# Attention in a stored-key kernel: a new order of steps within each batch's slot

### What is the reference?

```python
def _L1_xattn_ref(q, k, v, mask, wq_w, wq_b, wk_w, wk_b, wv_w, wv_b, wo_w, wo_b):
    ...
    def proj(x, w, b):
        y = x @ w.T + b
        return y.reshape(B, S, H, D_K).transpose(0, 2, 1, 3)
    Q = proj(q, wq_w, wq_b)
    K = proj(k, wk_w, wk_b)
    V = proj(v, wv_w, wv_b)
    scores = jnp.einsum('bhqd,bhkd->bhqk', Q, K) / jnp.sqrt(jnp.float32(D_K))
    scores = jnp.where(mask == 0, jnp.float32(1e-09), scores)
    attn = jax.nn.softmax(scores, axis=-1)
    out = jnp.einsum('bhqk,bhkd->bhqd', attn, V)
    out = out.transpose(0, 2, 1, 3).reshape(B, S, H * D_K)
    return out @ wo_w.T + wo_b
...
x = x + _L1_xattn_ref(_layernorm(x, axis=-1), ctx_1024, ctx_1024, mask_1x1xSxS2_ik1, ...)
```

### Which lines change?

No operation is added, removed or resized. Three of the steps are cut in two (the query and key transposes on TensorE, the high parts of query and key on ScalarE, the query and key biases on VectorE, and VectorE's masking is parted from the row maximum), and the lists of steps of TensorE, ScalarE and VectorE get a new order. On VectorE the key bias, the value bias and the input's low part are now done two batches ahead, the normalisation three. On TensorE the query transposes stand ahead of the transposes of the first half's probabilities, and the second half's value products stand last.

```diff
--- before.py
+++ after.py
@@ -1205,12 +1205,14 @@
                     mm = nc.tensor.matmul(out, a_lo, wT_hi[:, 0, c, :], start=False, stop=(c == DC - 1))
                 mm.then_inc(s_q[p], 1)
 
-            def front_transposes(m, p, i):
+            def query_transposes(m, p, i):
                 this(pe, s_ql, m, p)
                 for c in range(HC):
                     mm = nc.tensor.transpose(front[0][:].bitcast(F16)[:, c * P:(c + 1) * P],
                                              q_parts[:, 2 * c:2 * c + 2].rearrange("p h k d -> p (h k d)"), ident16[:])
                 mm.then_inc(s_qt[p], 1)
+
+            def key_transposes(m, p, i):
                 this(pe, s_kl, m, p)
 
                 last(pe, s_kT, m, p)
@@ -1269,16 +1271,17 @@
 
             def slot(on):
                 on(scores, 0, 0)
+                on(front_products, 1)
                 on(prob_transposes, -1, 1)
                 on(out_transposes, -2)
-                on(front_products, 1)
                 on(value_products, -1, 0)
                 on(scores, 0, 1)
+                on(query_transposes, 1)
+                on(out_product, -2)
                 on(prob_transposes, 0, 0)
-                on(out_product, -2)
-                on(front_transposes, 1)
+                on(front_in, 2)
+                on(key_transposes, 1)
                 on(value_products, -1, 1)
-                on(front_in, 2)
 
             slots(pe, slot)
 
@@ -1304,10 +1307,12 @@
                 this(act, s_tp, m, p)
                 A.activation(inT_hi[:].rearrange("p c t -> p (c t)"), front[0][:, 0:D], ACT.Copy).then_inc(s_th[p], 1)
 
-            def front_high(m, p, i):
+            def query_high(m, p, i):
                 this(act, s_q32, m, p)
                 q2 = q32[:].rearrange("p (h d) -> p h d", h=H).unsqueeze(2).to_broadcast([P, H, 2, DK])
                 A.activation(q_parts[:, :, 0:2, :], q2, ACT.Copy).then_inc(s_qh[p], 1)
+
+            def key_high(m, p, i):
                 this(act, s_k32, m, p)
                 k2 = k32[:].rearrange("p (h d) -> p h d", h=H).unsqueeze(2).to_broadcast([P, H, 2, DK])
                 A.activation(k_parts[:, :, 0:4:2, :], k2, ACT.Copy).then_inc(s_kh[p], 1)
@@ -1334,13 +1339,14 @@
                 A.activation(oT_hi[:].rearrange("p c t -> p (c t)"), oT_ps[:, 0:D], ACT.Copy).then_inc(s_oh[p], 1)
 
             def slot(on):
-                on(front_in, 1)
                 on(prob_copy, -1, 1)
+                on(query_high, 1)
                 on(out_high, -2)
-                on(front_high, 1)
                 on(exps, 0, 0)
+                on(key_high, 1)
+                on(query_copy, 1)
                 on(prob_copy, 0, 0)
-                on(query_copy, 1)
+                on(front_in, 2)
                 on(key_copy, 1)
                 on(exps, 0, 1)
 
@@ -1412,13 +1418,16 @@
                 V.tensor_tensor(inT_lo[:].rearrange("p c t -> p (c t)"), front[0][:, 0:D],
                                 inT_hi[:].rearrange("p c t -> p (c t)"), ALU.subtract).then_inc(s_tl[p], 1)
 
-            def front_bias(m, p, i):
+            def query_bias(m, p, i):
                 this(dve, s_q, m, p)
 
-                last(dve, s_kl, m, p)
                 last(dve, s_ql, m, p)
                 V.scalar_tensor_tensor(q32[:], front[0][:, 0:D], 1 / QS, biases[:, 0, :], ALU.mult, ALU.add).then_inc(s_q32[p], 1)
+
+            def key_bias(m, p, i):
                 dve.wait_ge(s_c[p], 16 * (m + 1))
+
+                last(dve, s_kl, m, p)
                 V.tensor_tensor(k32[:], kv_in[p][:, 0:D], biases[:, 1, :], ALU.add).then_inc(s_k32[p], 1)
 
             def value_bias(m, p, i):
@@ -1434,11 +1443,13 @@
 
             wide = [P, HC, P]
 
-            def softmax_top(m, p, i, r):
+            def softmax_mask(m, p, i, r):
                 this(dve, s_s[r], m, p)
                 dve.sem_inc(s_go)
                 V.copy_predicated(S[:, r], masked[:].unsqueeze(1).to_broadcast(wide),
                                   tiny[:].unsqueeze(1).to_broadcast(wide)).then_inc(s_mask[r][p], 1)
+
+            def softmax_top(m, p, i, r):
                 this(dve, s_mask[r], m, p)
                 V.tensor_reduce(top[:, r * HC:(r + 1) * HC], S[:, r], AX_X, ALU.max).then_inc(s_top[r][p], 1)
 
@@ -1473,16 +1484,19 @@
                 V.scalar_tensor_tensor(row, oT_ps[:, D:2 * D], 1 / WEIGHT_SCALE, row, ALU.mult, ALU.add).then_inc(s_done[p], 1)
 
             def slot(on):
-                on(front_low, 1)
-                on(normalise, 2)
+                on(softmax_mask, 0, 0)
+                on(query_bias, 1)
                 on(softmax_top, 0, 0)
-                on(front_bias, 1)
                 on(softmax_shift, 0, 0)
                 on(out_low, -2)
-                on(value_bias, 1)
+                on(value_bias, 2)
+                on(softmax_mask, 0, 1)
                 on(softmax_top, 0, 1)
                 on(finish, -2)
                 on(softmax_shift, 0, 1)
+                on(key_bias, 2)
+                on(front_low, 2)
+                on(normalise, 3)
                 on(divide, -1)
                 on(row_statistics, -3)
```

### What does the profiler show before the change?

The page is one execution under the profiler, slowest core; times in us unless marked ns, Lnnn a source line. Parts: engine busy times, 40 slices in busy tenths (PEclk is TensorE's granted clock), DMA queues, the critical chain, the costliest instruction groups (busy, mean ns, idle before and its releaser), DMA issues. The chain is left out here.

```text
span 1655.3 us, 31801 instructions
## 1 busy us (share of the span) xinstructions
PE 1325.4 (80%) x10494; PEld 1078.6 (65%) x10495; DVE 1189.2 (72%) x2040; ACT 849.1 (51%) x1282; POOL 505.1 (31%) x491
## 2 busy tenths in 40 slices
PE   6989999999999539999357888888889499760087
PEld 3469888888898317988346777777878344220076
DVE  3869865566555487975288888888887576998844
ACT  4856533333333225643045555565554466987654
POOL 3235755555543113553222332222224000000000
PEclk9999999999999769999757888788786599995599
DMA  9878523322232556832330000000000100336211
GB/s 324 294 240 230 121 50 51 51 48 45 48 51 27 167 165 185 248 53 34 77 123 13 20 25 19 19 19 19 19 20 1 39 0 1 140 128 241 101 45 58
DMA packets 108871, 147.32 MB, mean 89 GB/s; under 512 B 17136, under 2 KB 84720, under 8 KB 106992
## 3 DMA queue, kind: packets, MB, share of 16 engines
q1 hardware_dynamic: 87280, 116.31, 21.3%
q0 software_dynamic: 21504, 29.83, 10.7%
HBM read 92.62 MB, written 53.49 MB: 88 GB/s over the span
## 5 line engine op out<-in xcount | busy, mean ns | idle before, releaser
L734 ACT ACTIVATE top_x_all<-top_h_ps,top_b1T 128x256 f32<-128x256 f32 x448 | 184.5, 475 | 300.2 <-PE top_h_ps L580 290.9
L578 PE MATMUL top_h_ps<-top_xT_hi,top_w_hi 128*128 128x256 f16 x896 | 244.8, 273 | 2.0 <-issue 2.0
L580 PE MATMUL top_h_ps<-top_xT_hi,top_w_lo 128*128 128x256 f16 x896 | 244.7, 273 | 0.4 <-issue 0.4
L579 PE MATMUL top_h_ps<-top_xT_lo,top_w_hi 128*128 128x256 f16 x896 | 244.7, 273 | 0.3 <-issue 0.3
L596 PE MATMUL top_y_ps<-top_w_hi,top_x_all 128*128 x896 | 244.2, 273 | 0.0
L598 PE MATMUL top_y_ps<-top_w_hi,top_x_all 128*128 x896 | 244.2, 273 | 0.0
L597 PE MATMUL top_y_ps<-top_w_lo,top_x_all 128*128 x896 | 244.2, 273 | 0.0
L931 DVE CAST top_x_all<-top_x_all 128x512 f16<-128x512 f32 x224 | 97.4, 435 | 151.4 <-ACT top_x_all L734 147.8
L933 DVE TENSOR_TENSOR top_x_all<-top_x_all 128x512 f16<-128x512 f32 x224 | 155.6, 695 | 7.7
L387 POOL DMA_INDIRECT x_sum<-top_x_all,top_row_of_slot x56 | 94.6, 1689 | 177.6 <-DVE top_x_all L945 159.5
L1236 PE MATMUL attn_S<-attn_ident,attn_prob 128*128 128x128 f32 x512 | 92.8, 340 | 65.0 <-ACT attn_prob L1326 65.0
(11 more groups left out here) (321 smaller groups left out, 3241.4 us busy)
## 6 DMA issues: line engine op xcount, KB each, us to landing
top_staged<-in_L_xattn_W SPq DMA_DIRECT2D x32, 512.0 KB
top_staged<-in_L_ffn_w SPq DMA_DIRECT2D x32, 512.0 KB
up_raw<-ffn_u_all SPq DMA_DIRECT2D x48, 256.0 KB, 2.1
ffn_yT<-up_raw SPq DMA_DIRECT2D x12, 1024.0 KB, 4.8
kv_rows<-top_w_lo SPq DMA_DIRECT2D x32, 256.0 KB, 4.0
attn_kv_in<-kv_rows SPq DMA_DIRECT2D x32, 256.0 KB, 2.6
top_w_lo<-in_ctx SPq DMA_DIRECT2D x4, 1024.0 KB, 10.4
top_x_all<-in_x SPq DMA_DIRECT2D x4, 1024.0 KB, 12.0
```

Of the source, the lines that this page charges most:

```text
L578: nc.tensor.matmul(out, hi, xT_hi[p][:, c, :], start=(c == 0), stop=False)
L579: nc.tensor.matmul(out, hi, xT_lo[p][:, c, :], start=False, stop=False)
L580: last = nc.tensor.matmul(out, lo, xT_hi[p][:, c, :], start=False, stop=(c == DC - 1))
L734: last = nc.scalar.activation(h32[:, fc * R:(fc + 1) * R], h_ps[:, b, q * R:(q + 1) * R], ACT.Relu, bias=b1T[:, bass.ds(e * FC + fc, 1)], ...
```

### How long did it take before?

| | |
|---|---|
| median of 3 runs | 1655.54 us (1653.73 to 1659.61) |
| profiled execution, its own time | 1657.05 us |
| span of its profile | 1655.3 us, mean granted TensorE clock 0.874 |
| busy share of the span: PE, DVE, ACT, POOL | 80%, 72%, 51%, 31% |
| in 1120 to 1180 us (inside attention): busy PE, DVE, ACT, POOL | 50.69, 51.55, 34.48, 18.96 us of 60 |
| granted clock in the six 60 us windows from 880 to 1240 us | 0.84, 0.87, 0.78, 0.81, 0.83, 0.77 |

### Did it help?

Faster: a run takes 4.9% less time than it did.

The changed kernel takes 1573.43 us (1572.07 to 1577.15) against 1655.35 us, a ratio of 0.9505 with a 95% interval of 0.9481 to 0.9529.

A forecast was written before the change was run, and what follows sets the result against it. Attention was taken as bound by a loop through VectorE, ScalarE and TensorE: (13.64 - 12.2) x 31 slots = 45 us, less a few for a longer start and end, about 42 us. Forecast 1614 us, range 1592 to 1642 us.

The forecast's parts named there:

- The loop: In attention, VectorE to the first exponential, ScalarE, TensorE's tail, then VectorE again set the 13.64 us slot; both sides cut.
- The division and the statistics: In attention, claimed to leave VectorE's path to the first exponential and follow the second half; no size of their own.
- present clock of about 0.82: In attention, TensorE's busy time was put at 11.5 us per slot, less if fewer pauses let the clock rise.
- VectorE's floor: In attention, what VectorE must do per batch: 13.64 - 1.67 = 11.97 us, less other small waits.
- predicted slot of 12.2 us: Attention's new time per batch, down from 13.64 us, with some handovers between VectorE and TensorE still exposed.
- The mask copy: In attention, one VectorE copy of two takes 2.19 us beside GpSimd, mean 1.71; possible second gain, given no size.
- The rival way: TensorE's query transposes wait for ScalarE and GpSimd, holding up everything behind: slot 14.0 us, time 1667 us; slower 0.08.

### Why was the prediction right in direction and too small by half?

**The main cause.** The larger part of the 82 us, about 47, is time that TensorE no longer loses at half speed. A slot, the time from one batch's division to the next, took 13.64 us in the mean in the kernel before and 11.46 us where the granted clock was 1.00; in the changed kernel these were 10.99 and 10.32 us. So at full clock the new order is worth 35 us in 31 slots, and 47 us are left to the stretches in which TensorE ran at 1.2 GHz in place of 2.4 GHz. That such stretches cost this much was shown without any change of order: ten useless products put into TensorE's pause raised the attention's mean granted clock from 0.82 to 0.95 and brought the time from 1659.4 to 1609.0 us, 50 us less. The split is not exact. The clock of the changed kernel's steady slots is 0.93, below the filled kernel's 0.96, and the new order also loses less at nearly the same clock (a slot of 11.2 us at 0.85, against 13.1 us at 0.87 in the old order); how the 47 us divide between a higher clock and a smaller loss at a low one was not measured. The rest is the order itself. With the clock raised by the useless products, and GpSimd held back so that it no longer slows VectorE's mask copy, the old order took 1600.7 us, and only the new order goes on to 1573.4 us.

**The loop was read rightly in the main.** The prediction said that VectorE, ScalarE's exponential and TensorE's tail (from the transposes of the first half's probabilities to the value products) formed a loop which the change shortens on both sides. VectorE's wait for value products fell from 53.4 to 12.3 us and TensorE's wait for exponentials ahead of the probability transposes from 65.0 to 1.6 us. Each side has its price: a slot of the changed kernel at full clock took 10.32 us, one with three VectorE steps put back and TensorE's pause filled took 11.07 us, and the one slot near full clock (0.98) with TensorE's query transposes and output product put back took 11.59 us. One item was misread. The division and the statistics were counted among what leaves VectorE's path, but in the new list, as in the old, they stand last in the slot, ahead of the next slot's mask copies. What left the path is the input's low part, the normalisation and the key bias, about 0.4 us each.

**The first step that failed: the clock was taken as given.** The prediction costed TensorE at the present clock of about 0.82 and let a higher one stand as an unpriced remark. Yet the trace of the kernel before held the price: one steady slot at 1.00 took 11.46 us, others at 0.87 and 0.75 took 13.1 and 13.9 us. A row of slot length beside granted clock would have shown 2.2 us per slot between the mean slot and the full-clock one, more than the whole 1.4 us that was forecast. A lower clock also goes with the loss of the whole gain when either half of the change is taken out. With the three VectorE steps put back the kernel took 1658.7 us, nearly every slot at a clock of 0.75; with TensorE's tail put back it took 1665.9 us, with slots at 0.60 to 0.98. At or near full clock these cost 0.75 and 1.27 us per slot, 23 and 39 us; the kernels lost 85 and 92 us. In the first of them useless products in TensorE's pause brought the time down to 1616.2 us, half of the loss; for the second, where the 39 us rest on one slot, the clock's share was not tested.

**The second: VectorE's floor was mis-sized.** It was set at 13.64 - 1.67 = 11.97 us. That figure still held 0.97 us in which one of the two mask copies stood behind GpSimd, and other waits of VectorE. In the changed kernel VectorE is busy 10.2 us in a full-clock slot, and that slot takes 10.32 us. So the predicted slot of 12.2 us was above what the engines needed; 10.99 us was measured, and the difference of 1.2 us over 31 slots is 37 of the 40 us by which the forecast missed. Both steps share in it: ten of the 24 steady slots still ran at about 0.85, little above the old clock, and took 11.2 to 11.3 us, a microsecond below the forecast slot; the other 14, at 1.00, took 10.3 to 10.5 us.

**The mask copy was named, but left out of the sum.** Its mean fell from 1.71 to 1.28 us, 27 us in all. What that is worth depends on who sets the slot. With GpSimd held back in the old order it gave nothing (1658.2 us), and with TensorE's pause filled as well 8 us (1609.0 to 1600.7 us). With GpSimd's low part of the key moved back onto it in the new order, the kernel lost 25 us (1598.6 us): the mask copy took 1.61 us, the value bias 0.79 us in place of 0.46, and the clock fell somewhat too. A slot of that run at a clock of 0.97 took 11.66 us with VectorE busy 11.56 us, no less than the old order's full-clock slot, in which VectorE was busy 11.32 of 11.46 us. So the 1.14 us that the new order is worth at full clock need both, the shorter loop and the mask copy out of GpSimd's way.

**The rival way was real but small.** The prediction feared that the query transposes, now ahead of the probability transposes, would wait for GpSimd's low part. They do, 15.6 us over the whole attention, but a full-clock slot of 10.32 us with VectorE busy 10.2 us holds such a wait of 0.41 us and leaves it next to nothing to cost. In one of the slower slots the granted clock fell to 0.50 right after the same wait; what that costs was not tested.

How far a given pause lowers the clock stays open. In the one full-clock slot of the kernel before, TensorE had paused 2.12 us and kept its clock, and after a pause of the same length in the next slot its products ran at half speed (granted clock 0.50).

### What carries over to other kernels?

Set slot length beside granted clock for single rounds of a loop before costing a change of order: where the same instructions take 11.5 us in one round and 13.9 us in another, the clock is a term of the sum, and removing a pause on TensorE can return more than the pause (here its idle time in the attention fell by 42 us and the time by twice that). Work removed from an engine counts only where that engine sets the round: keeping GpSimd off the mask copy was worth nothing in the old order and 8 us once the clock was up, and undoing it in the new order cost 25 us. A filler of useless products in the pause is a cheap way to see what the clock costs.

### What did the runs show of the hardware?

Useless products in a pause of TensorE made a kernel 2.9% faster: the granted clock rose from 0.82 to 0.95. In the traces 256-column products follow each other at 0.21 us where it is 0.50 and at 0.11 us where it is 1.00. The Trainium skill, "TensorE: Matmul & The Clock Gate", section "What's actually happening", says that "the default state is throttled, and activity releases the throttle"; the filled runs agree with that.

The mask copy took 1.22 us alone and 2.19 us when GpSimd's low part of the key had started 0.25 us ahead of it. It ended 1.3 us after the 1.16 us which that operation takes alone were over, as if it had stood still until then; GpSimd's next operation took 1.71 us in place of 0.73. Row maximum and shift, which read the scores from PSUM, stayed at 1.22 us beside GpSimd. The Trainium skill, "SBUF — State Buffer", section "Who interferes with whom", has it that a VectorE instruction with two SBUF inputs contends with a GpSimd instruction that reads SBUF; its section "Summary: rules for kernel authors" adds that the second one to issue blocks until the first finishes. The mask copy reads mask and filling value from SBUF, and the times agree.
